# Seeding the inverse norms by logarithm and exponential on ScalarE in a pipelined recurrent attention kernel

## The chip, the cores and the metric

The kernel runs on the 8 cores of one Trainium2 chip. Each core works on one of 8 sequences and no core talks to another. The time is the device time of the slowest core in microseconds, as the median of several executions.

## The reference

```python
x = L0_attn_x                                  # (8, 512, 128)
xn = _layernorm(x)
s = _L0_attn_ref(xn, ...)                      # causal attention, 16 heads of 8, softmax, + bo
g = silu(_L0_ffn_ref(xn, ...))                 # six layers, below
x = x + s * g

for i in range(DEPTH):                         # DEPTH = 6
    x = attn_layer(shift_tokens(x), Wqkv[i], q_scale[i], k_scale[i], Wo[i]) + x
    x = ffn_layer(shift_tokens(x), ln_g[i], ln_b[i], W1[i], b1[i], W2[i], b2[i]) + x

# attn_layer: 16 heads of 64
q = l2norm(q) * qs ; k = l2norm(k) * ksc       # t / max(norm(t), 1e-12)
# rotary embedding with a position scale, then attention in windows of 32
# with one window of look-back, softmax, @ Wo
# ffn_layer: layer norm, @ W1, a * gelu(gate), @ W2
```

The change touches `l2norm`: for each token, 16 + 16 numbers 1/sqrt(sum of squares).

## The kernel before

Each core first does the single causal attention (up to about 106 us in the trace), then the six layers. A layer is cut into four tiles of 128 tokens, so there are 24 jobs, numbered n = 4 * layer + tile (`NJOBS`). Job n needs the result of job n - 4, the same tile a layer below. The jobs overlap: about four are in flight, each at another stage.

The order of the work is written out by hand. `TIMES` (L32) gives for each engine a list of parts (kind, index, time); `plan` (L66) adds `PERIOD * n` for job n and sorts, and each engine runs its parts in that order, waiting on semaphores for what it needs. The times do nothing but fix each engine's own order; those of different engines do not share an origin.

The parts of one job, with the lines that issue them:
- `proj` 0 to 5: TensorE multiplies the tile by a sixth of Wqkv into one of two PSUM banks (L714); 0, 1 are q, 2, 3 are k, 4, 5 are v. ScalarE squares q and k (L394) or copies v (L390). VectorE multiplies q and k by the rotary tables (L523); projection i waits for the square and the product of projection i - 2. POOL adds the two halves (`add`, L301).
- `squares`: VectorE sums the squares per head (L531), once for q and once for k.
- `norms` 0 to 11: VectorE forms 1/sqrt of these 128x32 sums: a lower bound (L539), a seed by an integer shift and a subtraction from a constant (L541, L546), then three Newton rounds of three steps (L549, L552, L554). Each step waits for the one before. POOL multiplies q and k by the result (`scale`, L309), after all twelve (`RN_STEPS`).
- `turn` 0 to 3: TensorE transposes q and k through one PSUM bank (L722), ScalarE copies each out (L404). POOL copies the tail of the preceding tile's keys (`tail`, L316).
- `score` 0, 1: TensorE (L736 mask, L743), VectorE maximum and subtraction (L567, L571), ScalarE Exp (L408). `sum`: VectorE sum and reciprocal (L576, L580), POOL scaling (L321). `turnp`: transpose (L754), ScalarE copy (L414). `pv`: L772, ScalarE copy (L419). `wo`: L780, VectorE residual (L587).
- feed-forward: `mean` L788 with two ScalarE reads (L424, L427), `var` L793 and L560, `rstd` on POOL (L294), `wide` L796 with L593 and L596 that give xn, `up` L806 with ScalarE Gelu (L435) and VectorE (L604), `down` L814 with VectorE's residual (L614), which frees the first projection of job n + 4.

ScalarE's table loads are placed by the compiler, each right ahead of the activation that needs it and behind that activation's waits.

In the full pipeline, TensorE's order in one period is as follows, with a the newest job, b the one before it, then c and d: proj0(a) turn0(b) var(d) proj1(a) turn1(b) turnp0(c) proj2(a) turn2(b) pv0(c) proj3(a) turnp1(c) wide(d) turn3(b) pv1(c) up(d) score0(b) wo(c) proj4(a) down(d) score1(b) proj5(a) mean(c).

VectorE does squares1, then wide(d), then all twelve `norms`, then score0(b), the feed-forward product, and only then the rotary product of projection 3.

Of the kernel before, what the change touches and what calls it, by code (L numbers as in the profile page):

```python
# [5 lines left out]
CORES, S, D = 8, 512, 128  # L6
TT = S // 128
DEPTH = 6
H = 16
# [24 lines left out]
        ("shift", 0, 81.14), ("wo", 0, 103.05), ("down", 0, 152.01),  # L34
    ],
    "pool": [
        ("tables", 0, -88.90), ("add", 0, -77.39), ("add", 1, -74.14), ("tail", 0, -74.06),
        ("scale", 0, -73.12), ("add", 2, -71.97), ("scale", 1, -63.83), ("scale", 2, -63.72),
        ("add", 3, -60.64), ("scale", 3, -55.86), ("sum", 0, -43.23), ("sum", 1, -38.30), ("rstd", 0, -23.35),
    ],  # L40
    "act": [
        ("proj", 0, 46.39), ("proj", 1, 50.87), ("proj", 2, 54.55), ("proj", 3, 57.78), ("proj", 4, 63.92),
        ("proj", 5, 64.86), ("turn", 0, 66.19), ("turn", 1, 70.12), ("turn", 2, 74.79), ("turn", 3, 79.08),
        ("score", 0, 80.00), ("score", 1, 84.89), ("turnp", 0, 90.23), ("pv", 0, 93.56), ("turnp", 1, 97.33),
        ("pv", 1, 97.56), ("mean", 0, 101.73), ("up", 0, 116.80),
    ],
    "dve": [
        ("proj", 0, -96.91), ("proj", 1, -94.20), ("squares", 0, -94.06), ("proj", 2, -92.56),
        ("squares", 1, -92.26), ("norms", 0, -90.83), ("norms", 1, -90.66), ("norms", 2, -90.41),
        ("norms", 3, -89.72), ("norms", 4, -89.65), ("norms", 5, -89.49), ("norms", 6, -89.09),  # L50
        ("norms", 7, -88.76), ("norms", 8, -87.60), ("norms", 9, -87.48), ("norms", 10, -85.49),
        ("norms", 11, -84.25), ("proj", 3, -81.18), ("score", 0, -63.82), ("sum", 0, -61.08),
        ("score", 1, -60.70), ("sum", 1, -58.83), ("wo", 0, -42.94), ("var", 0, -41.93), ("wide", 0, -35.83),
        ("up", 0, -26.81), ("down", 0, -24.35),
    ],
    "pe": [
        ("proj", 0, -67.16), ("proj", 1, -65.48), ("proj", 2, -63.77), ("proj", 3, -61.21), ("proj", 4, -52.03),
# [19 lines left out]
TABLES_UNIT = 20  # L77
X_SLOT = 20
K_LEAD = 4


NEWTON = 3
RN_STEPS = 3 + 3 * NEWTON
MAGIC = float(0x5f3759df)


def past(count):

    return max(count, 0)


def build(nc, x_in, table_in, ident_in, mask_in, wqkv1_in, wo1_in, bo_in, wattn_dram, wffn_dram, out):
# [3 lines left out]
    with ExitStack() as ctx:  # L96
        def sb(name, shape, dt=fp32):
            return ctx.enter_context(nc.sbuf_tensor(name, shape, dt))
# [795 lines left out]
```

## Time and profile before

| | us |
|---|---|
| median of 3 runs | 566.22 |
| lowest, highest | 565.77, 586.5 |
| the profiled execution | 566.5 |
| its span, slowest core | 564.7 |
| spans of the 8 cores | 559.8 to 564.7 |

The profile is one execution, seen on the slowest core. Engines are PE (TensorE matmul), PEld (TensorE weight load), DVE (VectorE), ACT (ScalarE), POOL (GpSimd). The span holds three parts: the first attention up to about 106 us, the 24 jobs, and the output. A busy share over the span averages over all three; the stretches and the timelines tell them apart. Matmuls are pipelined, so in a timeline their durations overlap; the chain of work shows what each adds.

### The profile page before, as it was taken

The page shows a single profiled execution, that of the slowest core. Times are in us where ns is not written, and L with a number is a line of the kernel's source. Part 1 is how long each engine was busy: PE and PEld are TensorE (multiplying, and loading weights), DVE is VectorE, ACT ScalarE, POOL GpSimd, SP SyncE. Part 2 cuts the span into 40 slices and gives each one's busy share as a digit, 9 for nine tenths or more (in the row PEclk, how much of TensorE's full clock was granted, in tenths as well). Part 3 has the DMA queues.
Part 4 walks back from the last instruction along what each step waited for, and adds up shares of the span by engine and source line. Part 5 has one row for each costly group of instructions (what it writes and reads, how often), then busy time and mean ns, then how long its engine had stood idle before and what let it go on. Part 6 is the DMA issues. An engine that isn't in the chain of part 4 may idle for free.

```text
span 564.7 us, 22437 instructions; the slowest of 8 cores (559.8 to 564.7 us)
## 1 busy us (share of the span) xinstructions
PE 513.7 (91%) x9052; PEld 373.6 (66%) x9052; DVE 463.7 (82%) x1088; ACT 352.1 (62%) x719; POOL 349.1 (62%) x362
## 2 busy tenths in 40 slices
PE   1889999767899999999999999999999999999884
PEld 1556656334677767777777777777777776777773
DVE  4577877457889998999999999899999999999433
ACT  1765554234386775867767677677676776776633
POOL 2266666266767865778667787577775776866310
PEclk9999999978899999999999999999999999999968
DMA  8300000221011141211412115121150211110100
GB/s 229 113 2 2 1 2 1 81 106 38 4 40 40 30 153 50 78 39 32 152 48 80 39 31 173 29 79 41 30 185 26 70 41 31 40 35 9 41 2 20
DMA packets 7318, 31.66 MB, mean 56 GB/s; under 512 B 1136, under 2 KB 2544, under 8 KB 6448
## 3 DMA queue, kind: packets, MB, share of 16 engines
q1 hardware_dynamic: 7216, 30.22, 17.5%
q8 instruction: 74, 1.21, 0.9%
q14 instruction: 28, 0.23, 0.1%
HBM read 18.16 MB, written 0.26 MB: 33 GB/s over the span
## 4 chain that ended last, share of the span: by engine, by line
PE 76%; issue 10%; DVE 8%; ACT 4%; DMA 1%; POOL 0%; DVEq 0%; ACTq 0%; POOLq 0%
PE pj L714 24%; PE tp L780 8%; PE fb L806 6%; PE tq L722 6%; PE so L743 5%; PE so L772 5%; PE so L655 4%; PE fb L814 3%; PE fb L655 3%; ACT sq L394 2%; PE tp L754 2%; PE so L736 2%; DVE xn L596 1%; PE tp L663 1%; PE tq L663 1%
## 5 line engine op out<-in xcount | busy, mean ns | idle before, releaser
L714 PE MATMUL pj<-wattn,x 128*128 128x512 f32 x288 | 157.1, 629 | 6.6 <-DVE rots L523 6.4
L309 POOL TENSOR_TENSOR rots<-rots,rn 128x512 f32<-128x512 f32 x96 | 99.3, 1045 | 55.8 <-DVE rn L554 55.8
L523 DVE TENSOR_TENSOR rots<-pj,ltable 128x1024 f32<-128x1024 f32 x96 | 117.0, 1220 | 16.1 <-ACT sq L394 7.8
L301 POOL TENSOR_TENSOR rots<-rots 128x512 f32<-128x512 f32 x96 | 122.6, 1277 | 7.2 <-DVE rots L523 6.1
L722 PEld LDWEIGHTS tq<-ident,rots 128*128 128x128 f32 x384 | 46.5, 143 | 41.0 <-issue 39.5
L278 POOL TENSOR_TENSOR p<-p,rinv 128x128 f32<-128x128 f32 (+3 forms) x64 | 46.2, 723 | 41.7 <-DVE rinv L498 40.9
L321 POOL TENSOR_TENSOR p<-p,rinv 128x512 f32<-128x512 f32 x48 | 50.2, 1045 | 33.0 <-DVE rinv L580 33.0
L394 ACT ACTIVATE sq<-pj 128x512 f32<-128x512 f32 x96 | 57.5, 598 | 19.4 <-PE pj L714 18.9
L531 DVE TENSOR_REDUCE n<-sq 128x16 f32<-128x1024 f32 x48 | 58.3, 1214 | 6.2 <-ACT sq L394 6.2
L722 PE MATMUL tq<-ident,rots 128*128 128x128 f32 x384 | 58.8, 276 | 2.6 <-issue 1.4
L772 PEld LDWEIGHTS so<-pT,vbuf 64*64 64x64 f32 x3072 | 51.1, 138 | 13.6 <-ACT pT L414 9.0
L772 PE MATMUL so<-pT,vbuf 64*64 64x32 f32 x3072 | 56.7, 223 | 3.6 <-ACT pT L414 1.4
L714 PEld LDWEIGHTS pj<-wattn,x 128*128 128x128 f32 x288 | 44.8, 195 | 16.8 <-issue 13.5
L419 ACT COPY oT<-so 128x512 f32<-128x512 f32 x48 | 28.1, 586 | 39.2 <-PE so L772 39.2
L780 PE MATMUL tp<-oT,wattn 128*128 128x128 f32 x384 | 51.0, 288 | 0.0
L780 PEld LDWEIGHTS tp<-oT,wattn 128*128 128x128 f32 x384 | 46.6, 198 | 2.2 <-issue 0.2
L806 PE MATMUL fb<-xn,wffn 128*114 128x128 f32 (+1 forms) x288 | 38.9, 287 | 5.4 <-DVE xn L596 5.1
L743 PE MATMUL so<-kT,qT 64*32 64x64 f32 x3072 | 41.0, 225 | 0.0
L424 ACT ACTIVATE xc<-fb 128x128 f32<-128x128 f32 x24 | 6.7, 278 | 53.0 <-PE fb L788 53.0
L806 PEld LDWEIGHTS fb<-xn,wffn 128*114 128x114 f32 (+1 forms) x288 | 34.0, 183 | 8.0 <-DVE xn L596 7.5
L571 DVE TENSOR_TENSOR p<-so,nmax 128x512 f32<-128x512 f32 x48 | 33.2, 692 | 5.3 <-DVE nmax L567 0.5
L743 PEld LDWEIGHTS so<-kT,qT 64*32 64x32 f32 x3072 | 37.6, 106 | 0.0
(118 smaller groups left out, 955.9 us busy)
## 6 DMA issues: line engine op xcount, KB each, us to landing
wattn<-in_wattn SPq DMA_DIRECT2D x6, 2176.0 KB, 11.7
vbuf<-vbuf SPq DMA_DIRECT2D x24, 384.0 KB, 3.5
wffn<-in_wffn SPq DMA_DIRECT2D x6, 537.5 KB, 5.3
vbuf<-vbuf SPq DMA_DIRECT2D x18, 128.0 KB, 3.5
table<-in_table SPq DMA_DIRECT2D x1, 512.0 KB, 13.7
xtok<-in_x SPq DMA_DIRECT2D x1, 256.0 KB, 3.8
sq<-in_wo SPq DMA_DIRECT2D x1, 256.0 KB, 4.6
out<-rots SPq DMA_DIRECT2D x2, 128.0 KB, 1.9
```

The source lines that it names most:

```text
L301: nc.gpsimd.tensor_tensor(own, own, other, ALU.add).then_inc(added, 1)
L309: nc.gpsimd.tensor_tensor(r3, r3, rn[:, n % 2, at:at + H // 2].unsqueeze(2).broadcast_to([128, H // 2, DH]), ALU.mult).then_inc(normed, 1)
L321: nc.gpsimd.tensor_tensor(p3, p3, rinv[:, U % F_RING, :].unsqueeze(2).broadcast_to([128, 8, 2 * W]), ALU.mult).then_inc(pn_ready, 1)
L394: nc.scalar.activation(sq[:, qkv, 512 * a:512 * a + 512], pj[:, a, :], ACT.Square).then_inc(sq_ready, 1)
L523: nc.vector.tensor_tensor(rots[:, qk::2, part].rearrange("p k (h d) -> p k h d", d=DH), src.unsqueeze(1).broadcast_to([128, 2, H // 2, DH] ...
L531: nc.vector.reduce_sum(n2[:, H * i:H * i + H], sq[:, i, :].rearrange("p (h d) -> p h d", d=DH), AX.X).then_inc(n2_ready, 1)
L714: mm(pj[:, i % 2, :], x[:, 128 * t:128 * t + 128], wattn[:, l % 2, 512 * i:512 * i + 512], start=True, stop=True).then_inc(proj_ready, 1)
L722: done = tr(tq[:, 0, 128 * i4:128 * i4 + 128], rot[:, qk, at:at + 128], ident[:, :])
L743: done = mm(sc[32 * c:32 * c + 32, r, at:at + 2 * W], qT[half, t, pair, W * win:W * win + W], kT[half, t, pair, W * win:W * win + 2 * W], ...
L772: done = mm(ob[64 * r:64 * r + 64, w, W * pair:W * pair + W], values[half, t, DH * h:DH * h + DH], pT[half, U % 2, 2 * r + pair // 4, pair ...
L780: done = mm(tp[:, 0, 0:128], wattn[:, l % 2, at:at + D], oT[:, n % 2, pair, :, :, :].rearrange("p a b c -> p (a b c)"), start=(pair == 0), ...
L806: done = mm(up_bank[j][0:rows, 128 * side:128 * side + 128], wffn[:, l % 2, first + FC * j:first + FC * j + rows], xn[:, :], start=True, s ...
```

## The change

The seed of the inverse norms is made on ScalarE as exp(-0.5 * ln(n2 * 2^16) + 8 * ln 2), and one Newton round follows on VectorE in place of three. So `norms` has four steps: the lower bound, then the three of one round. A new part `seed` on ScalarE holds the two activations, each 128x32; it waits for the lower bound, and the first step of the round waits for it.

ScalarE's table sets are loaded by hand by a helper `tables(name)`, which emits a load when the set is another than the last. It is called ahead of the waits of `seed`, `score` and `up`, at the start and ahead of the last Silu.

All five lists of `TIMES` are new. In the full pipeline TensorE's order becomes: proj0(a) turn1(b) proj1(a) mean(d) turn2(b) turnp0(c) proj2(a) var(d) pv0(c) proj3(a) turnp1(c) proj4(a) turn3(b) wide(d) pv1(c) up(d) score0(b) wo(c) down(d) proj5(a) turn0(a) score1(b).

VectorE's: proj0(a) sum1(c) proj1(a) var(d) proj2(a) squares0(a) squares1(a) wide(d) norms0(a) proj3(a) norms1(a) norms2(a) norms3(a) up(d) score0(b) wo(c) down(d) sum0(b) score1(b).

ScalarE's: proj0(a) turn1(b) score1(c) mean(d) proj1(a) turnp0(c) proj2(a) turn2(b) pv0(c) proj3(a) turnp1(c) proj4(a) turn3(b) pv1(c) seed(a) up(d) score0(b) proj5(a) turn0(a).

POOL's: sum1(c) tail(b) add1(a) rstd(d) add2(a) scale0(a) scale1(a) scale2(a) add3(a) sum0(b) scale3(a), then add0 of the next job.

```diff
--- before.py
+++ after.py
@@ -1,3 +1,5 @@
+import math
+
 import numpy as np
 from concourse import mybir
 from contextlib import ExitStack
@@ -31,34 +33,32 @@
 PERIOD = 18.48
 TIMES = {
     "sync": [
-        ("shift", 0, 81.14), ("wo", 0, 103.05), ("down", 0, 152.01),
+        ("shift", 0, 45.73), ("wo", 0, 68.05), ("down", 0, 162.07),
     ],
     "pool": [
-        ("tables", 0, -88.90), ("add", 0, -77.39), ("add", 1, -74.14), ("tail", 0, -74.06),
-        ("scale", 0, -73.12), ("add", 2, -71.97), ("scale", 1, -63.83), ("scale", 2, -63.72),
-        ("add", 3, -60.64), ("scale", 3, -55.86), ("sum", 0, -43.23), ("sum", 1, -38.30), ("rstd", 0, -23.35),
+        ("tables", 0, -100.62), ("add", 0, -74.43), ("add", 1, -71.85), ("add", 2, -65.66),
+        ("scale", 0, -62.73), ("scale", 1, -62.71), ("scale", 2, -62.00), ("add", 3, -61.30),
+        ("scale", 3, -57.95), ("tail", 0, -53.57), ("sum", 0, -40.73), ("sum", 1, -36.22), ("rstd", 0, -15.75),
     ],
     "act": [
-        ("proj", 0, 46.39), ("proj", 1, 50.87), ("proj", 2, 54.55), ("proj", 3, 57.78), ("proj", 4, 63.92),
-        ("proj", 5, 64.86), ("turn", 0, 66.19), ("turn", 1, 70.12), ("turn", 2, 74.79), ("turn", 3, 79.08),
-        ("score", 0, 80.00), ("score", 1, 84.89), ("turnp", 0, 90.23), ("pv", 0, 93.56), ("turnp", 1, 97.33),
-        ("pv", 1, 97.56), ("mean", 0, 101.73), ("up", 0, 116.80),
+        ("proj", 0, 8.37), ("proj", 1, 11.84), ("proj", 2, 13.44), ("proj", 3, 14.90), ("proj", 4, 17.56),
+        ("seed", 0, 19.39), ("proj", 5, 24.07), ("turn", 0, 25.77), ("turn", 1, 28.08), ("turn", 2, 32.97),
+        ("turn", 3, 36.60), ("score", 0, 40.70), ("score", 1, 48.23), ("turnp", 0, 49.95), ("pv", 0, 51.84),
+        ("turnp", 1, 52.09), ("pv", 1, 55.41), ("mean", 0, 67.02), ("up", 0, 75.02),
     ],
     "dve": [
-        ("proj", 0, -96.91), ("proj", 1, -94.20), ("squares", 0, -94.06), ("proj", 2, -92.56),
-        ("squares", 1, -92.26), ("norms", 0, -90.83), ("norms", 1, -90.66), ("norms", 2, -90.41),
-        ("norms", 3, -89.72), ("norms", 4, -89.65), ("norms", 5, -89.49), ("norms", 6, -89.09),
-        ("norms", 7, -88.76), ("norms", 8, -87.60), ("norms", 9, -87.48), ("norms", 10, -85.49),
-        ("norms", 11, -84.25), ("proj", 3, -81.18), ("score", 0, -63.82), ("sum", 0, -61.08),
-        ("score", 1, -60.70), ("sum", 1, -58.83), ("wo", 0, -42.94), ("var", 0, -41.93), ("wide", 0, -35.83),
-        ("up", 0, -26.81), ("down", 0, -24.35),
+        ("proj", 0, -107.00), ("proj", 1, -106.56), ("proj", 2, -104.18), ("squares", 0, -102.18),
+        ("squares", 1, -101.39), ("norms", 0, -97.96), ("proj", 3, -97.78), ("norms", 1, -97.45),
+        ("norms", 2, -97.45), ("norms", 3, -96.73), ("score", 0, -76.16), ("sum", 0, -74.11),
+        ("score", 1, -71.96), ("sum", 1, -69.69), ("wo", 0, -57.49), ("var", 0, -51.06), ("wide", 0, -42.66),
+        ("up", 0, -39.93), ("down", 0, -38.12),
     ],
     "pe": [
-        ("proj", 0, -67.16), ("proj", 1, -65.48), ("proj", 2, -63.77), ("proj", 3, -61.21), ("proj", 4, -52.03),
-        ("proj", 5, -49.81), ("turn", 0, -47.81), ("turn", 1, -45.49), ("turn", 2, -45.20), ("turn", 3, -41.46),
-        ("score", 0, -35.90), ("score", 1, -31.49), ("turnp", 0, -26.89), ("pv", 0, -26.11),
-        ("turnp", 1, -24.23), ("pv", 1, -22.70), ("wo", 0, -16.54), ("mean", 0, -12.19), ("var", 0, -10.85),
-        ("wide", 0, -4.59), ("up", 0, -0.35), ("down", 0, 4.07),
+        ("proj", 0, 28.19), ("proj", 1, 29.89), ("proj", 2, 33.70), ("proj", 3, 35.89), ("proj", 4, 36.52),
+        ("proj", 5, 44.40), ("turn", 0, 44.73), ("turn", 1, 47.79), ("turn", 2, 50.90), ("turn", 3, 55.58),
+        ("score", 0, 59.28), ("score", 1, 63.79), ("turnp", 0, 70.52), ("pv", 0, 72.45), ("turnp", 1, 72.95),
+        ("pv", 1, 76.14), ("wo", 0, 77.98), ("mean", 0, 85.87), ("var", 0, 89.97), ("wide", 0, 92.92),
+        ("up", 0, 94.89), ("down", 0, 99.18),
     ],
 }
 
@@ -80,8 +80,12 @@
 
 
 NEWTON = 3
-RN_STEPS = 3 + 3 * NEWTON
+RN_STEPS = 4
+LOG_LIFT = 16
 MAGIC = float(0x5f3759df)
+
+
+EXP_LN, GELU, SILU = "natural_log_exp_and_others", "gelu_and_others", "silu_and_others"
 
 
 def past(count):
@@ -132,6 +136,8 @@
         var = sb("var", [128, 1])
         rstd = sb("rstd", [128, 1])
         half_neg = sb("half_neg", [128, 1])
+        lift = sb("lift", [128, 1])
+        logs = sb("logs", [128, 2 * H])
 
         qT = sb("qT", [128, TT, PAIRS, 128])
         kT = sb("kT", [128, TT, PAIRS, W + 128])
@@ -188,9 +194,9 @@
          f_sa_ready, f_v_zeroed) = (sem("f_" + name) for name in (
              "ln_step normed x_turned x_ready projected act_copied kT_ready k_act k_dve scored max_ready exp_ready inverse_ready "
              "p_normed p_turned pT_ready values_ready o_copied y_ready sa_ready v_zeroed").split())
-        (lt_ready, proj_ready, sq_ready, prod_ready, v_ready, added, n2_ready, rn_step, normed, turned,
+        (lt_ready, proj_ready, sq_ready, prod_ready, v_ready, added, n2_ready, rn_step, log_ready, seeded, normed, turned,
          turn_out, tail_ready) = (sem(name) for name in (
-             "lt_ready proj_ready sq_ready prod_ready v_ready added n2_ready rn_step normed turned "
+             "lt_ready proj_ready sq_ready prod_ready v_ready added n2_ready rn_step log_ready seeded normed turned "
              "turn_out tail_ready").split())
         (sc_ready, mx_ready, shifted_ready, p_ready, sum_ready, ri_ready, pn_ready, tp_ready, pt_ready, pv_ready,
          o_ready, y_ready, x_attn) = (sem(name) for name in (
@@ -204,7 +210,7 @@
         g_ready, gated, out_turned, res_ready = sem("g_ready"), sem("gated"), sem("out_turned"), sem("res_ready")
 
         block = ctx.enter_context(nc.Block())
-        NZERO = 4
+        NZERO = 5
 
 
         head_mask = lambda u: bo[:, 1 + u // 4 + 4 * (u % 4):2 + u // 4 + 4 * (u % 4)]
@@ -255,7 +261,7 @@
         def _(pool):
 
             nc.gpsimd.memset(v1, 0.0).then_inc(f_v_zeroed, 1)
-            for a, value in ((mean_w[:, :], 1.0 / D), (half_neg[:, :], -0.5), (kT[:, 0, :, 0:W], 0.0)):
+            for a, value in ((mean_w[:, :], 1.0 / D), (half_neg[:, :], -0.5), (lift[:, :], 0.5 * LOG_LIFT * math.log(2.0)), (kT[:, 0, :, 0:W], 0.0)):
                 nc.gpsimd.memset(a, value).then_inc(zero_ready, 1)
             pool.wait_ge(const_in, NCONST)
             pool.wait_ge(zero_ready, 1)
@@ -323,6 +329,15 @@
 
         @block.scalar
         def _(act):
+            loaded = []
+
+            def tables(name):
+
+                if loaded != [name]:
+                    nc.scalar.preload_act_table_set(name)
+                    loaded[:] = [name]
+
+            tables(EXP_LN)
             act.wait_ge(const_in, NCONST)
             nc.scalar.copy(ident_b[:, :], ident[:, :]).then_inc(const_ready, 1)
             nc.scalar.copy(mask[:, :], maskf).then_inc(const_ready, 1)
@@ -393,6 +408,15 @@
                         act.wait_ge(n2_ready, past(2 * (n - 1) + qkv + 1))
                         nc.scalar.activation(sq[:, qkv, 512 * a:512 * a + 512], pj[:, a, :],
                                              ACT.Square).then_inc(sq_ready, 1)
+                elif kind == "seed":
+
+                    tables(EXP_LN)
+                    act.wait_ge(rn_step, RN_STEPS * n + 1)
+                    nc.scalar.activation(logs[:, :], n2[:, :], ACT.Ln, scale=float(2 ** LOG_LIFT)).then_inc(log_ready, 1)
+                    act.wait_ge(log_ready, n + 1)
+
+                    act.wait_ge(normed, past(4 * (n - 1)))
+                    nc.scalar.activation(rn[:, n % 2, :], logs[:, :], ACT.Exp, bias=lift[:, 0:1], scale=-0.5).then_inc(seeded, 1)
                 elif kind == "turn":
                     qk, a = i // 2, i % 2
 
@@ -404,6 +428,7 @@
                     nc.scalar.copy(dst, src).then_inc(turn_out, 1)
                 elif kind == "score":
                     U = UNITS * n + i
+                    tables(EXP_LN)
                     act.wait_ge(shifted_ready, U + 1)
                     nc.scalar.activation(p[:, U % F_RING, :], p[:, U % F_RING, :], ACT.Exp).then_inc(p_ready, 1)
                 elif kind == "turnp":
@@ -426,6 +451,7 @@
                     act.wait_ge(xn_ready, n)
                     nc.scalar.copy(xc[:, :], fb[:, 0, 0:128]).then_inc(xc_ready, 1)
                 elif kind == "up":
+                    tables(GELU)
                     act.wait_ge(wffn_in[l % 2], 16 * (l // 2 + 1))
 
                     act.wait_ge(hid_ready, 3 * n)
@@ -435,6 +461,7 @@
                         nc.scalar.activation(gate[0:rows, j, :], up_bank[j][0:rows, 0:128], ACT.Gelu,
                                              bias=wffn[0:rows, l % 2, VEC_AT + 6 + j:VEC_AT + 7 + j]).then_inc(gate_ready, 1)
 
+            tables(SILU)
             for c in range(2):
                 act.wait_ge(x_ffn, NJOBS - 2 + 2 * c)
                 for rows, later in HALVES:
@@ -532,25 +559,18 @@
                                          AX.X).then_inc(n2_ready, 1)
                 elif kind == "norms":
                     m2, y, tmp = n2[:, :], rn[:, n % 2, :], rtmp[:, :]
-
-                    dve.wait_ge(rn_step, RN_STEPS * n + i)
                     if i == 0:
                         dve.wait_ge(n2_ready, 2 * n + 2)
                         nc.vector.tensor_scalar(m2, m2, 1e-24, None, ALU.max).then_inc(rn_step, 1)
                     elif i == 1:
-                        nc.vector.tensor_scalar(tmp.bitcast(i32), m2.bitcast(i32), 1, None,
-                                                ALU.logical_shift_right).then_inc(rn_step, 1)
-                    elif i == 2:
-
-                        dve.wait_ge(normed, past(4 * (n - 1)))
-                        nc.vector.tensor_scalar(y.bitcast(i32), tmp.bitcast(i32), -1.0, MAGIC, ALU.mult,
-                                                ALU.add).then_inc(rn_step, 1)
-                    elif i % 3 == 0:
+                        dve.wait_ge(seeded, n + 1)
                         nc.vector.scalar_tensor_tensor(out=tmp, in0=y, scalar=-0.5, in1=y, op0=ALU.mult,
                                                        op1=ALU.mult).then_inc(rn_step, 1)
-                    elif i % 3 == 1:
+                    elif i == 2:
+                        dve.wait_ge(rn_step, RN_STEPS * n + 2)
                         nc.vector.tensor_tensor(tmp, tmp, m2, ALU.mult).then_inc(rn_step, 1)
                     else:
+                        dve.wait_ge(rn_step, RN_STEPS * n + 3)
                         nc.vector.scalar_tensor_tensor(out=y, in0=tmp, scalar=1.5, in1=y, op0=ALU.add,
                                                        op1=ALU.mult).then_inc(rn_step, 1)
                 elif kind == "var":
```

## Rows read from the trace of the kernel before

**Rows 1.** The page: busy time of the engines, and the granted TensorE clock in 40 slices.
```profile
PE 513.7 (91%) x9052; PEld 373.6 (66%) x9052; DVE 463.7 (82%) x1088; ACT 352.1 (62%) x719; POOL 349.1 (62%) x362
...
PEclk9999999978899999999999999999999999999968
```

**Rows 2.** Stretches: length, busy PE, PEld, DVE, ACT, POOL, clock, DMA share, GB/s.
```profile
106.90:124.20 17.30, 10.98 (x24) 4.60 (x24) 10.48 (x19) 5.22 (x9) 9.34 (x9) 0.80 0.47 152
...
297.60:315.00 17.40, 17.11 (x351) 13.04 (x350) 16.37 (x37) 12.48 (x24) 13.31 (x13) 1.00 0.22 65
...
540.40:564.70 24.30, 16.29 (x196) 14.04 (x189) 6.98 (x22) 8.18 (x17) 1.59 (x2) 0.71 0.04 12
```

**Rows 3.** The chain of work in one steady period: start, length, what.
```profile
285.23 0.97 issue
...
286.91 1.56 PE fb L806 x12
288.48 0.23 PE so L736 x8
288.71 0.66 PE so L743 x49
289.37 1.98 PE tp L780 x16
...
295.05 0.86 PE pj L714 x2
...
296.46 0.97 PE pj L714 x2
...
297.87 0.44 PE tp L754 x4
...
300.67 1.07 PE pj L714 x2
...
302.56 0.97 issue
```

**Rows 4.** TensorE's timeline in that period; in brackets the idle time before it.
```profile
286.91 1.56 PE L806 MATMUL fb<-xn,wffn 128*114 128x128 f32 x12 [0.22 <-DVE xn L596]
```

**Rows 5.** VectorE's timeline in that period: the first and last of 12 `norms`.
```profile
286.77 0.17 DVE L539 TENSOR_SCALAR n<-n 128x32 f32<-128x32 f32 x1
...
289.22 0.19 DVE L554 SCALAR_TENSOR_TENSOR rn<-rtmp,rn 128x32 f32<-128x32 f32 x1
...
290.81 0.86 DVE L604 SCALAR_TENSOR_TENSOR ffbuf<-fb,wffn,ffbuf 114x128 f32<-114x128 f32 x3
```

**Rows 6.** Groups by line on ScalarE: busy, mean ns, idle before and releaser.
```profile
L435 ACT ACT_TABLE_LOAD x23 | 29.5, 1283 | 11.9 <-PE fb L806 11.9
...
L408 ACT ACT_TABLE_LOAD x22 | 28.2, 1283 | 0.4
...
L424 ACT ACTIVATE xc<-fb 128x128 f32<-128x128 f32 x24 | 6.7, 278 | 53.0 <-PE fb L788 53.0
...
L335 ACT ACTIVATE vbuf<-sa,bo 128x512 f32<-128x512 f32 x8 | 5.6, 711 | 0.0
```

**Rows 7.** ScalarE's timeline in the steady period, around the Gelu.
```profile
286.75 0.59 ACT L419 COPY oT<-so 128x512 f32<-128x512 f32 x1 [0.59 <-PE so L772]
288.14 1.28 ACT L435 ACT_TABLE_LOAD   x1 [0.80 <-PE fb L806]
289.44 0.89 ACT L435 ACTIVATE ffbuf<-fb,wffn 114x128 f32<-114x128 f32 x3
```

**Rows 8.** The fill: TensorE's timeline, and last the chain of work at job 3.
```profile
117.64 3.75 PE L714 MATMUL pj<-wattn,x 128*128 128x512 f32 x4 [4.00 <-DVE rots L523]
...
133.27 0.30 PE L736 MATMUL so<-mask,ident_b 64*32 64x256 bf16 x8 [3.08 <-DVE p L571]
...
134.49 3.17 PE L714 MATMUL pj<-wattn,x 128*128 128x512 f32 x4
...
154.52 0.86 PE pj L714 x2
```

**Rows 9.** The drain: TensorE's timeline at the third `turn` of the last job.
```profile
525.59 0.63 PE L722 MATMUL tq<-ident,rots 128*128 128x128 f32 x4 [0.39 <-ACT qT L404]
```

## The prediction

> **What bounds the kernel now.** I read the engine shares of the page first. TensorE is busy 91% of the span, VectorE 82%, and the clock line shows full speed in all but the first and last stretches of the layers [rows 1]. A mean of 91% hides where the other 9% are, so the table of stretches comes next. In a period of the full pipeline TensorE is busy 17.11 of 17.40 us; in the first period of the layers 10.98 of 17.30 at a clock of 0.80; in the last 24.3 us it is busy 16.29 at 0.71 [rows 2]. The reader should see three regions with different limits: a middle where TensorE is full, and two edges where one or two jobs run alone and latency counts.
>
> For the middle I read the chain of work through one period. It repeats after 17.33 us (285.23 to 302.56) and is a string of TensorE groups, with one piece off TensorE: after the fourth projection ends at 301.74 comes a Square, a sum of squares, the two steps that give xn, and then the matmuls of the feed-forward, which start 2.50 us after that projection [rows 3]. TensorE has other work in most of that time; its timeline says that it idles 0.22 us there, released by xn [rows 4]. So 17.11 us of the period are TensorE's own work. Whatever VectorE saves, the middle cannot give more than those 0.22 us plus what a better order of matmuls gives.
>
> **What is removed.** The twelve steps of `norms` run from 286.77 to 289.41 in one steady job, 0.22 us each [rows 5]. Eight go: 8 x 0.22 = 1.76 us of VectorE per job. In the middle VectorE is behind TensorE, so this alone is worth nothing directly; it opens room for another order. At the edges the same steps lie on the path.
>
> **What is added.** `seed` brings a logarithm and an exponential of 128x32 on ScalarE and two handovers. The nearest row is the Square of 128x128, 278 ns; with an operand in memory the 128x512 multiplication takes 711 ns [rows 6]. So one of the two costs between nearly nothing and 0.71 us, the pair at most 1.42. Being nearest to the first row, and smaller, I take 0.6 us for the pair with its handovers. ScalarE is busy 12.4 of 17.4 us, so there is space [rows 2].
>
> **Table loads.** There are 23 loads for Gelu and 22 for Exp, 1.28 us each [rows 6]. In the new ScalarE order, a period has `seed`, `up`, `score` 0, `score` 1: logarithm and exponential share one set, so the switches stay two per job and their sum is unchanged. What moves is where they stand: today the load for Gelu comes after the wait for the `up` matmuls (0.80 us idle, load, then Gelu) [rows 7]; by hand it comes before that wait. Gelu starts straight behind its load in that timeline (288.14 + 1.28, then 289.44) [rows 7]. The Trainium skill (ScalarE: Activation LUTs, "What ACT_TABLE_LOAD costs") charges each switch 1283 ns plus a drain of about 1380 ns; by it one switch would be 2.66 us. The load agrees with this trace, the drain does not show in it; it is kept as a rival below.
>
> **What the new order does in the middle.** I laid the new TensorE order out by the durations of the chain: a projection 0.86, behind `var` 0.97, behind a `pv` group 1.07 and behind a score about as much, a transpose group 0.44, a score group 0.23 + 0.66, `wo` 1.98, `up` 1.56 [rows 3]. The same groups run once per job, so only neighbours matter. Today projection 1 follows `var` and takes 0.97; now it follows a transpose, 0.86. The other neighbours keep their price. That is 0.11 us, and the work becomes 17.0 us per period. Then the waits, each against the TensorE work that now covers it:
> - xn: the chain of 2.50 us from the end of projection 3 to `up`. Today `turnp` 1, `wide`, `turn` 3 and `pv` 1 cover it but for 0.22. Now projection 4 stands there too, 0.86 more: spare 0.64. The idle time should go.
> - `turnp` 0 to `pv` 0: projection 2 and `var`, 0.98 us, cover a ScalarE copy of 0.59 and its handovers: spare 0.3. Narrow.
> - `pv` 1 to `down`: on ScalarE the copy 0.59, the seed 0.6, the load 1.28, two Gelu groups 0.6 (three take 0.89), then VectorE 0.86, and 0.15 of handovers: 4.08 us [rows 5, 7]. TensorE covers it by `up` 1.56, score 0.89 and `wo` 1.98 = 4.43: spare 0.35. Narrow too, and the place where the seed is paid for if it is dear. Behind it wait `down`, then the residual on VectorE, and the projection of the job four later.
> - squares and norms to `scale`: with 1.76 us less on VectorE and the rest of `norms` behind projection 3's product, the first `scale` ends about 3 us before `turn` 0 wants it.
>
> So a full period should take 17.0 us in place of 17.33. Twenty of the 24 jobs run in full periods: 20 x 0.33 = 6.6; because two waits are narrow I count 6.0.
>
> **The fill.** TensorE waits 4.00 us for the last product of job 0, because VectorE does all twelve steps before it, then runs four matmuls at the lower clock, 3.75 us; it waits 3.08 us more at the second score of job 0, behind the norms of job 1, and again gets the lower clock, 3.17 us for four [rows 8]. The new VectorE order puts one step of the norms before projection 3's product and three after it. Laid out with the durations above, projection 5 of job 0 starts at 116.0 and not at 117.64, projection 0 of job 2 at 132.6 and not about 136.1, and projection 0 of job 3 at 147.2 and not at 154.52 [rows 8]. That is 7.3 us if nothing else waits; I take 5.5, since the lower clock can return. Of the clock the Trainium skill (TensorE: Matmul & The Clock Gate, "What's actually happening") says that there are two levels and that idleness brings the lower one; the trace agrees, four matmuls take 3.75 us behind the 4.00 us of idling, and two of the same take 0.86 in the middle. A rule that makes idleness dearer would give more than I count.
>
> **The drain.** The transposes of the last job share one bank of PSUM and wait for each copy, 0.39 us at the third [rows 9]. `turn` 0 now stands a period earlier, and the second score does not wait behind the Gelu load. My layout gives 2.3 us; I take 2.0.
>
> **Sum.** 6.0 + 5.5 + 2.0 = 13.5 us off the profiled execution, 566.5 (span 564.7 and 1.8 around it): 553.0. That execution lies 0.3 above the median of the runs, 566.22, so the forecast is 552.7 us. About 2% is what a measurement of this kernel can tell from no change: faster means below 554.9, slower above 577.5.
>
> **Rivals.**
> 1. Everything as laid out, 6.6 + 7.3 + 2.3 = 16.2, and the lower clock does not come back in the fill: 547 to 550 us. For it: the stalls removed are those that precede the slow matmuls. Against: a layout by hand leaves out every small wait. Chance 0.12.
> 2. Another wait takes the place of xn in the middle (`pv` 0 behind its copy, or the seed at 1.42 us, which makes the third chain 4.90 against 4.43). The period stays between 17.3 and 17.5, only the edges gain 7.5 us: 558.7, or 561.5 at 17.47. For it: two covers have only 0.3 us. Against: ScalarE has 5 us of free time per period. Chance 0.30.
> 3. The edges don't gain either, because the new order has the transposes of a job ahead of the next projection and TensorE stands there in the fill: 563 to 567. The change then does nothing measurable. Chance 0.10.
> 4. Slower: ScalarE reaches the Gelu late. Place: the queue `pv` 1 copy, seed, load, Gelu. With 0.35 us spare, each further us of delay is a us per period. A delay of 1.06 us undoes both gains (0.35 + 0.33 + 7.5/20); at 1.63 us it is slower by 2%, for instance 2 us of delay give 585. One seed pair at its upper bound is 0.8, not enough alone. Chance of over 2% slower 0.05. By the page's drain, 1.38 us on the one switch in this chain, the period would be 18.03 and the time 572.7: within 2%; its chance, 0.03, is inside that of no change.
>
> **How the numbers follow.** Forecast 552.7 with its own range 550 to 555, chance 0.40; rival 1 0.12; rivals 2, 3 and the drain 0.43; slower 0.05. The range of 8 in 10 reaches from rival 1 to the upper value of rival 2: 547 to 562.5. Faster by over 2%: 0.40 + 0.12 and a part of rival 2's lower side, 0.54. Within 2%: 0.41. Slower: 0.05.
>
> **What would show it.** Right: four `norms` steps per job; two activations of 0.2 to 0.3 us at `seed`; 23 + 22 or so table loads, the Gelu load without idle time before it; the chain repeating after 17.0 us with no 0.97 us piece that ends in xn; job 3's first projection near 149. Wrong: TensorE idle before `down` or `pv` 0 in every period; a period at 17.3 or more; an idle stretch of over 2 us before `turn` 0 of job 0 that costs the fill again.

## The result, and the profile after

The changed kernel takes 558.8 us (558.25 to 559.77) against 566.79 in the same comparison: ratio 0.9866, 95% interval 0.9849 to 0.9883. It is faster, by 1.3%; the forecast was 552.7, 2.4%. In some executions of any of these kernels the cores of one die show a lower granted clock and take some per cent longer; ratios here and below are of executions without that. The profiled execution took 559.3 us with a span of 557.5, on core 2; the cores lie between 549.3 and 557.5, further apart than before (559.8 to 564.7).

The page after, engine shares and clock, and the groups that answer to [rows 6] and to the wait for Gelu:

```profile
PE 510.7 (92%) x9052; PEld 377.5 (68%) x9052; DVE 433.3 (78%) x896; ACT 362.7 (65%) x767; POOL 348.1 (62%) x363
...
PEclk9999999979999998999999999999998999999966
...
L337 ACT ACT_TABLE_LOAD x47 | 60.3, 1283 | 1.6 <-PEq L907 0.7
...
L624 DVE SCALAR_TENSOR_TENSOR ffbuf<-fb,wffn,ffbuf 114x128 f32<-114x128 f32 (+1 forms) x72 | 20.8, 345 | 37.1 <-ACT ffbuf L461 37.1
```

VectorE has 192 instructions less (8 x 24) and is busy 30 us less; TensorE 3 us less. The table loads are 47, as before (23 + 22 + 2). VectorE's idle time of 37.1 us ahead of L624 is the wait for Gelu, 7.6 us before: the steps of the norms used to fill it.

The chain of work of the changed kernel, core 2 (start, length, what), at the first projection of job 3, of jobs 11 to 13, and of job 23:

```profile
148.03 1.05 PE pj L734 x2
...
278.40 1.50 PE fb L826 x12
...
280.59 2.08 issue
...
287.93 1.05 PE pj L734 x2
...
304.73 1.06 PE pj L734 x2
...
321.53 1.05 PE pj L734 x2
...
498.34 1.07 PE pj L734 x2
```

Three things are to be seen. The clean period is 16.80 us (287.93 to 304.73 to 321.53), 0.2 better than forecast and 0.53 better than the 17.33 of [rows 3]. Job 3 starts at 148.03 and not at the 154.52 of [rows 8]: the fill gave 6.5 us. And yet job 23 starts 350.3 us after job 3, while the chain of before has `504.53 0.86 PE pj L714 x2`, 350.0 us after 154.52. Twenty periods of 16.80 are 336.0, so 14.3 us are lost in the middle; before, 20 x 17.33 = 346.6 left 3.4. The whole gain of the middle, 10.6 us, was given back. The tail behind job 23's start went from 60.2 to 59.2. So the 7.2 us of span are 6.5 in the fill and 1.0 in the drain, less 0.3 lost in the middle.

Of the 14.3 us, 14.0 lie in four long periods, one per layer: jobs 6, 10, 14 and 18 take 19.9, 19.1, 21.4 and 20.8 us to the next. Two things happen there. First, TensorE's timeline of core 2, all lines with idle time that nothing in the profile releases, in the middle:

```profile
209.18 0.55 PE L792 MATMUL so<-pT,vbuf 64*64 64x32 f32 x22 [1.37 <-issue]
...
282.67 0.42 PE L763 MATMUL so<-kT,qT 64*32 64x64 f32 x21 [2.08 <-issue]
...
346.26 0.57 PE L792 MATMUL so<-pT,vbuf 64*64 64x32 f32 x22 [2.69 <-issue]
...
421.78 0.74 PE L792 MATMUL so<-pT,vbuf 64*64 64x32 f32 x17 [2.03 <-issue]
```

TensorE stops in the middle of a group, 8.2 us in sum. Core 4, the next slowest, has 8.7 us with a longest stop of 3.03. Before, core 0 had three such stops, 1.36, 0.37 and 0.48 us.

A stop can cost more than its own length. Behind the third the granted clock is 0.51, the lower level of 1.2 GHz, and a projection takes 2.00 us in the chain in place of 0.86. A row of stretches (length, busy PE, PEld, DVE, ACT, POOL, clock, DMA share, GB/s), then the chain:

```profile
346.70:350.10 3.40, 3.40 (x13) 1.92 (x8) 0.60 (x1) 1.56 (x3) 1.17 (x2) 0.51 0.96 242
```

```profile
346.83 2.00 PE pj L734 x2
```

That period is 4.62 us longer than a clean one, of which 2.69 are the stop and 1.93 the rest, without any VectorE step stretched in it. Behind the first and the fourth stop the clock falls too (0.50 and 0.51); behind the second it stays at 1.00, and that period is 2.3 longer with a stop of 2.08. SyncE's timeline shows what starts ahead of the second stop:

```profile
265.93 0.33 SPq L249 DMA_DIRECT2D wattn<-in_wattn  x1
...
269.46 0.63 SPq L252 DMA_DIRECT2D wffn<-in_wffn  x1
```

Both weight loads run together here, and the feed-forward load lands after 12.9 us, 5.3 before. Ahead of the first stop the attention load stands alone, issued at 195.65.

Second, one period in four is longer even on a core without stops there. VectorE's, POOL's and TensorE's timelines of core 0 in such a period:

```profile
205.55 2.27 DVE L616 TENSOR_SCALAR xn<-diag,wffn 128x128 f32<-128x128 f32 x1
...
205.39 2.35 POOL L276 TENSOR_TENSOR ltable<-table,wattn 128x1024 f32<-128x1024 f32 x1
...
207.88 1.57 PE L826 MATMUL fb<-xn,wffn 128*114 128x128 f32 x12 [1.54 <-DVE xn L616]
```

The step that gives xn takes 2.27 us in place of 0.35 and ends when POOL's table product of the next layer ends; TensorE idles 1.54 us. On core 0 this is so in all four layers of the middle, and the long periods are about 1.7 us longer: 18.4 to 18.5, and 20.0 where a stop is added. On core 2 the product fell on the first norms step twice, 2.48 us in the fill and 2.33 at 207.62 in place of 0.18, and on xn once, 2.13 us at 419.29; there the stops of TensorE hide most of it. The new POOL order had put `tables` into the gap ahead of the scalings, just where VectorE runs those two steps.

### The profile page after: what moved, and what is told of

Its sections match the earlier page's. It is cut to its first block, busy times and chain, and to the rows that moved or that the text cites. A ratio compares the mean times of both kernels' runs of the same rounds, so it can differ in the third digit from the quotient of the medians.

```text
span 557.5 us, 22270 instructions; the slowest of 8 cores (549.3 to 557.5 us)
## 1 busy us (share of the span) xinstructions
PE 510.7 (92%) x9052; PEld 377.5 (68%) x9052; DVE 433.3 (78%) x896; ACT 362.7 (65%) x767; POOL 348.1 (62%) x363
## 3 DMA queue, kind: packets, MB, share of 16 engines
q1 hardware_dynamic: 7216, 30.22, 18.4%
## 4 chain that ended last, share of the span: by engine, by line
PE 78%; issue 8%; DVE 5%; POOL 5%; ACT 2%; DMA 1%; POOLq 0%; ACTq 0%; DVEq 0%
PE pj L734 22%; PE so L792 8%; PE tp L800 7%; PE tq L742 7%; PE fb L826 6%; PE so L763 5%; PE so L675 4%; PE tp L774 4%; PE fb L834 3%; PE fb L675 3%; PE so L756 2%; POOL rots L307 2%; POOL rots L315 1%; PE tp L683 1%; PE tq L683 1%
## 5 line engine op out<-in xcount | busy, mean ns | idle before, releaser
L734 PE MATMUL pj<-wattn,x 128*128 128x512 f32 x288 | 155.7, 623 | 6.3 <-DVE rots L550 6.0
L315 POOL TENSOR_TENSOR rots<-rots,rn 128x512 f32<-128x512 f32 x96 | 98.1, 1042 | 63.6 <-DVE rn L574 63.5
L307 POOL TENSOR_TENSOR rots<-rots 128x512 f32<-128x512 f32 x96 | 122.4, 1276 | 18.4 <-DVE rots L550 18.2
L558 DVE TENSOR_REDUCE n<-sq 128x16 f32<-128x1024 f32 x48 | 56.2, 1210 | 3.7 <-ACT sq L409 3.7
L734 PEld LDWEIGHTS pj<-wattn,x 128*128 128x128 f32 x288 | 44.4, 194 | 15.6 <-issue 12.9
L624 DVE SCALAR_TENSOR_TENSOR ffbuf<-fb,wffn,ffbuf 114x128 f32<-114x128 f32 (+1 forms) x72 | 20.8, 345 | 37.1 <-ACT ffbuf L461 37.1
L800 PE MATMUL tp<-oT,wattn 128*128 128x128 f32 x384 | 49.4, 282 | 0.0
L433 ACT ACTIVATE p<-p 128x512 f32<-128x512 f32 x48 | 30.4, 633 | 28.3 <-DVE p L591 28.3
L800 PEld LDWEIGHTS tp<-oT,wattn 128*128 128x128 f32 x384 | 45.0, 193 | 2.2 <-issue 0.2
L826 PE MATMUL fb<-xn,wffn 128*114 128x128 f32 (+1 forms) x288 | 41.7, 300 | 0.8 <-DVE xn L616 0.8
## 6 DMA issues: line engine op xcount, KB each, us to landing
wffn<-in_wffn SPq DMA_DIRECT2D x6, 537.5 KB, 12.9
```

What stands on the lines that cost most here:

```text
L307: nc.gpsimd.tensor_tensor(own, own, other, ALU.add).then_inc(added, 1)
L315: nc.gpsimd.tensor_tensor(r3, r3, rn[:, n % 2, at:at + H // 2].unsqueeze(2).broadcast_to([128, H // 2, DH]), ALU.mult).then_inc(normed, 1)
L558: nc.vector.reduce_sum(n2[:, H * i:H * i + H], sq[:, i, :].rearrange("p (h d) -> p h d", d=DH), AX.X).then_inc(n2_ready, 1)
L734: mm(pj[:, i % 2, :], x[:, 128 * t:128 * t + 128], wattn[:, l % 2, 512 * i:512 * i + 512], start=True, stop=True).then_inc(proj_ready, 1)
L800: done = mm(tp[:, 0, 0:128], wattn[:, l % 2, at:at + D], oT[:, n % 2, pair, :, :, :].rearrange("p a b c -> p (a b c)"), start=(pair == 0), ...
L826: done = mm(up_bank[j][0:rows, 128 * side:128 * side + 128], wffn[:, l % 2, first + FC * j:first + FC * j + rows], xn[:, :], start=True, s ...
```

## The experiments

Ratios are to the kernel before, measured beside each run. Periods are read as above, from the starts of the first projections.

**Theory A, collision of the table product (rival B: it only delays the scalings).** One wait added:

```diff
                 if kind == "tables" and t == 0 and l:
+                    pool.wait_ge(rn_step, RN_STEPS * (n - 2) + 1)
                     layer_tables(l)
```

> The changed kernel, with one wait more: POOL starts the layer's rotary table product only after the first step of `norms` of that period has run. Theory A (VectorE's xn step and first norms step stand still while POOL's 2.35 us table product runs, in one period of four): the four periods of 18.5 us become 16.8 to 17.0, the xn and norms steps keep 0.35 and 0.18 us everywhere, and the time falls from 558.8 by 6 to 8 us, to about 552. Rival B (the table product only takes POOL's time ahead of the scalings, and they are late for TensorE): the product now starts later, so the long periods stay at 18.5 or more and the time does not fall.

Measured 556.99 us, ratio 0.9830 (0.9813 to 0.9848). Half of it came true. The xn step is short everywhere, by its line's durations (minimum, median, maximum) on core 2:

```profile
L617 DVE TENSOR_SCALAR xn<-diag,wffn x24: 345/346/348, 155.3 to 537.8; 128x128 f32<-128x128 f32 x24
```

The same holds on all eight cores. But the time fell by only 2 us, to 557 and not to about 552: on the slowest core, 7, TensorE stopped for 7.4 us in all in the middle, and these stops decided. The mechanism was shown, its price not yet.

**Theory C, the two loads together (rival D: any load does it).** Alone, with the table wait, and the reverse on the kernel before, where the line brings the loads together:

```diff
-        ("shift", 0, 45.73), ("wo", 0, 68.05), ("down", 0, 162.07),
+        ("shift", 0, 45.73), ("wo", 0, 68.05), ("down", 0, 117.01),
```

> The changed kernel, with only the place of the feed-forward weight load in SyncE's order moved back, so that it no longer starts 3.5 us behind the 2.2 MB attention weight load. Theory C (TensorE's pauses in the midst of a group of matmuls, 8.2 us in sum on the slowest core against 2.3 before, come from the two loads running together and delaying TensorE's instruction fetch): pauses fall to 2 to 4 us and the time to 553 to 555. Rival D (the pauses come with the attention load alone, at the faster pace of the stream): they stay near 8 us on the slowest core, and the time stays within 1 us of 558.8.

> Both edits of the last two together. If theories A and C hold and their losses are separate, the gains add up: 545 to 549 us. If the one hides the other, it is no faster than the better of the two.

```diff
-        ("shift", 0, 81.14), ("wo", 0, 103.05), ("down", 0, 152.01),
+        ("shift", 0, 81.14), ("wo", 0, 103.05), ("down", 0, 197.07),
```

> The kernel before the change, with only the feed-forward weight load moved in SyncE's order to right behind the attention weight load, as the changed kernel has it. Theory C: TensorE's pauses grow from 2.3 us to 5 to 8 on the slowest core, and the time from 566 to 569 to 572. Rival D: no change, within 1 us.

Measured: load apart 556.7 (ratio 0.9812, 0.9789 to 0.9835), which is faster than the changed kernel's 0.9866 but short of the 553 to 555 expected; both 552.76 (0.9756, 0.9740 to 0.9771), short of the 545 to 549 expected; the kernel before with the loads together 571.31 (1.0072, 1.0054 to 1.0090). All moved the way theory C says, and in the kernel before, the one line of SyncE's order makes it slower by 0.7%. On its core 4 the stops sum to 5.8 us; two of them stand behind the loads issued at 414.57 and 420.43:

```profile
423.57 1.13 PE L772 MATMUL so<-pT,vbuf 64*64 64x32 f32 x63 [0.51 <-issue]
...
430.33 0.65 PE L772 MATMUL so<-pT,vbuf 64*64 64x32 f32 x14 [2.40 <-issue]
```

Rival D is half right too: with the loads apart stops remain behind the attention load alone, 2.46, 1.59 and 1.48 us on core 7 of the kernel with both edits. That left the size of that load as the suspect.

**The load in quarters.** On top of both edits:

```diff
+            def load_attn(l, parts):
+                for c in parts:
+                    cols = slice(1024 * c, 1024 * c + 1024 if c < 3 else WCOLS)
+                    sp.dma_start(wattn[:, l % 2, cols], ...).then_inc(wattn_in[l % 2], 16)
...
                 if kind == "shift":
...
+                    if n >= TT - 1 and (n - (TT - 1)) % TT < 3 and ...:
+                        load_attn((n - (TT - 1)) // TT + 2, [(n - (TT - 1)) % TT])
...
                     sp.wait_ge(y_ready, n + 1)
-                    sp.dma_start(wattn[:, l % 2, :], ...)
+                    load_attn(l + 2, [3])
```

> The kernel with both earlier edits (552.8 us), and the 2.2 MB attention weight load of each layer cut into four loads, of which three are issued one, two and three periods ahead, as soon as their quarter of the weights is free. Theory C, taken further (what delays TensorE's instruction fetch is a long queue of weight packets at once): the pauses that are left, 4 to 6 us on the slowest core, fall to 1 or 2, and the time to 546 to 549. Rival D (pauses come with any load, whatever its size): four loads make as many or more pauses, 551 to 555.

Measured 544.9 us (544.73 to 545.25), ratio 0.9626 (0.9611 to 0.9641): faster than both kernels and better than expected. No core has a stop of TensorE in the middle any more, and the cores agree. Spans and clock by core, the longest and the shortest:

```profile
core 2: 542.9 us, clock 0.979
...
core 6: 540.8 us, clock 0.978
```

TensorE's timeline, the first projections of two jobs in a row, 16.80 us apart:

```profile
248.31 1.13 PE L742 MATMUL pj<-wattn,x 128*128 128x512 f32 x2
...
265.11 1.13 PE L742 MATMUL pj<-wattn,x 128*128 128x512 f32 x2
```

The quarter loads land after 5.5 to 6.2 us each, the whole one took 12. On core 2 the first four for a later layer are issued at 164.9, 181.1, 195.2 and 198.6 us, where the whole load is issued at 193.5 in the kernel with both edits (its core 2). So one part starts 29 us earlier and one 12; the other two start 2 and 5 us later, not "one, two and three periods ahead" as the expectation has it. Size and start changed together, and the runs don't tell them apart.

**What a stop is.** The traces hold the packets that bring TensorE's instructions, 16 KB each. One of the changed kernel, core 2, in the 0.1 us from 343.90 on (packets, MB, share of 16 engines):

```profile
q8 instruction: 1, 0.02, 66.8%
```

The share makes it 1.07 us long; it starts at 343.95. The stop at 346.26 ends 1.24 us after this packet has landed. The other three stops of that core end 1.51, 1.25 and 1.30 us after the end of such a packet. TensorE's queue has 74 such packets, and the trace has 18890 instructions of TensorE, 255 for each. Counted in these, 5052, 8123, 10684 and 13756 stand ahead of the four stops, which is a multiple of 256 between each two, to within one. In the traces of all thirteen kernels 174 stops of 0.3 us and more stand between 150 and 505 us, on all cores. Every one has the same remainder by 256, to within three, and every one ends 0.8 to 1.7 us behind an instruction packet. So a stop is TensorE waiting for its next block of instructions. That the packet comes late because of the weight packets is shown by the runs that changed the loads alone.

**The price of the collision.** The added wait of theory A taken out of the kernel in quarters again:

> The kernel with the load in quarters (544.9 us, no pauses of TensorE left), with the added wait ahead of POOL's table product taken out again. Where no pause hides it, theory A says what the collision of the table product with VectorE's xn or first norms step costs: four periods of 18.5 in place of 16.8 us and 0.3 in the fill, 7 us, so 551.5 to 552.5. If the small gain of 1.8 us that the same wait brought to the changed kernel were its true worth, the time would be 546.5 to 547.

Measured 554.21, ratio 0.9783 (0.9742 to 0.9824) against 0.9626: 0.0157 x 566.6 = 8.9 us, where 7 were expected; by the two intervals it lies between 5.7 and 12. The long periods are 18.5 us, 1.7 more than the clean ones, four times, and on six cores one or two of them are 19.9 to 20.0. On core 3, the slowest, the lower clock follows the idle time there, and `up` takes 2.82 us in the chain in place of 1.50:

```profile
209.31 2.82 PE fb L833 x12
```

On core 2 the collision comes back as it was:

```profile
207.28 2.28 DVE L623 TENSOR_SCALAR xn<-diag,wffn 128x128 f32<-128x128 f32 x1
...
207.12 2.35 POOL L283 TENSOR_TENSOR ltable<-table,wattn 128x1024 f32<-128x1024 f32 x1
```

So the 1.8 us that the same wait gave to the changed kernel was the price as seen past the stops of the slowest core, not the price.

The wait does not take all collisions away. In the kernel in quarters the product falls on the first step of the Newton round in each layer of the middle; VectorE's timeline of core 3, where POOL's product runs from 207.20 to 209.57:

```profile
207.04 1.22 DVE L558 TENSOR_TENSOR rots<-pj,ltable 128x1024 f32<-128x1024 f32 x1
208.57 1.05 DVE L575 SCALAR_TENSOR_TENSOR rtmp<-rn 128x32 f32<-128x32 f32 x1 [0.32 <-ACT rn L427]
```

The Newton step takes 1.05 us in place of 0.19, at a place where the period stays 16.8. The rotary product beside it keeps its 1.22.

**The same quarters on the kernel before:**

> The kernel before the change with only its attention weight load cut into the same four loads over three periods. Theory C: its few pauses, 2.3 us on the slowest core, go, and the time falls by 2 to 3 us, to 563 to 565. It tells how much of the fastest version's gain the old kernel could have had from the same edit.

Ratio 0.9965 (0.9937 to 0.9994), 2.0 us, as expected. The quarters alone don't bring the old kernel to 544.9.

**Seed or order.** The new seed with the old lists (norms at the old places, `seed` at 60.94 in ScalarE's list), and the new lists with the old twelve steps, without `seed` and with the table loads still by hand:

```diff
-        ("norms", 0, -97.96), ("proj", 3, -97.78), ("norms", 1, -97.45), ...
+        ("norms", 0, -97.96), ("proj", 3, -97.78), ("norms", 1, -97.45), ("norms", 2, -97.40), ... ("norms", 11, -96.95),
```

> The seed by logarithm and exponential, the single Newton round and the table loads by hand, but the order of the kernel before. Theory E (in the middle TensorE sets the pace, so less VectorE work alone is worth nothing there): the period stays between 17.1 and 17.3 us, and only the norms chain of the fill gives 1 to 2 us: 561 to 565. Rival F (the eight steps removed are the gain): the period falls to 16.8 and the time to about 556.

> The changed kernel's order and table loads, but the old inverse norms on VectorE: the integer seed and three Newton rounds, twelve steps, of which eleven stand where the new ones stood; no seed on ScalarE. Theory E (the order is the gain): the period stays at 16.8 to 17.0 us, the fill is 1 to 3 us longer, and the time 559 to 563. Rival F: the period goes back to 17.3 or more and the time to 566.

Measured: seed alone 563.51, ratio 0.9959 (0.9945 to 0.9974); order alone 564.8, ratio 0.9967 (0.9951 to 0.9984), a little above the 559 to 563 expected. First projections in a row, of the seed alone and then of the order alone:

```profile
238.25 1.12 PE L734 MATMUL pj<-wattn,x 128*128 128x512 f32 x2
...
255.66 1.13 PE L734 MATMUL pj<-wattn,x 128*128 128x512 f32 x2
...
273.00 1.13 PE L734 MATMUL pj<-wattn,x 128*128 128x512 f32 x2
```

```profile
241.40 1.12 PE L741 MATMUL pj<-wattn,x 128*128 128x512 f32 x2
...
258.19 1.13 PE L741 MATMUL pj<-wattn,x 128*128 128x512 f32 x2
```

The seed alone leaves the period at 17.3 to 17.4; the order alone brings it to 16.79, with three Newton rounds on VectorE. The eight steps removed buy nothing in a clean period of the middle. The order alone keeps the long periods, 18.1 to 20.7 us, so its 0.5 us per period is lost again. In the fill it is the other way: job 3 starts at 151.8 to 154.5 on the eight cores before, at 152.9 to 155.7 with the order alone, at about 146.5 to 151.5 with the seed alone, and at 146.1 to 148.0 with both.

**How much the seed may cost on ScalarE.** The logarithm three times, on the kernel with both edits:

> The kernel with both earlier edits, and the logarithm of the seed run three times in place of once, which adds about 0.53 us to ScalarE ahead of the load for Gelu. If the queue copy, seed, load, Gelu has about 0.15 us to spare ahead of `down`, as the changed kernel's trace looks (VectorE's product ends 0.15 us before `down` starts), the period grows by 0.4 us and the time by 7 to 9 us, to 560 to 562. If there is more cover, as the 0.35 us of the prediction, it grows by 0.2 and 4 us; if the seed is not on the path at all, nothing changes.

Ratio 0.9951 (0.9932 to 0.9970) against 0.9756: 11 us, more than the 7 to 9 expected. TensorE's and ScalarE's timelines:

```profile
235.39 1.13 PE L738 MATMUL pj<-wattn,x 128*128 128x512 f32 x2
...
249.67 0.94 PE L838 MATMUL fb<-ffbuf,wffn 114*128 114x128 f32 x6 [0.28 <-DVE ffbuf L628]
...
252.73 1.13 PE L738 MATMUL pj<-wattn,x 128*128 128x512 f32 x2
```

```profile
245.84 0.50 ACT L419 ACTIVATE logs<-n 128x32 f32<-128x32 f32 x2
...
246.72 1.28 ACT L338 ACT_TABLE_LOAD   x1
```

The row of x2 holds the two added logarithms. 0.53 us more on ScalarE (245.84 to 246.37) make the period 17.34 in place of 16.80: all of it arrives, 20 x 0.54 = 10.8 us. There is nothing to spare in this queue.

**The table loads by hand.** The load for Gelu behind the wait for `up`, on the kernel in quarters:

```diff
-                    tables(GELU)
...
                     act.wait_ge(hid_ready, 3 * n)
+                    act.wait_ge(up_ready, 2 * n + 1)
+                    tables(GELU)
```

> The kernel with the load in quarters, with the hand-written load for Gelu moved behind the wait for the first `up` matmuls, where the compiler had put it. In the new order ScalarE comes from the seed 0.2 us after those matmuls, so the load finds its wait fulfilled: no change in the middle, 544.5 to 546. If loading ahead of the wait is a part of the gain, the period grows by 0.3 us and the time by 6.

Ratio 0.9651 (0.9610 to 0.9691) against 0.9626: 1.4 us by the centres, inside the interval. The period stays 16.8. In the drain the load does wait, as at job 22 in ScalarE's timeline of core 2:

```profile
528.16 1.28 ACT L345 ACT_TABLE_LOAD   x1 [1.43 <-PE fb L835]
```

The tail of core 0 is 60.2 us with it and 59.3 without.

## Why the prediction was right or wrong

The range held the time and the direction was right; the forecast gained 13.5 us of which 8 came. The time lies near the range's upper end, which stood for a rival whose reason did not come.

*"Whatever VectorE saves, the middle cannot give more than those 0.22 us plus what a better order of matmuls gives."* Right, and shown by both halves: seed alone 17.3 to 17.4, order alone 16.79.

*"So a full period should take 17.0 us in place of 17.33"*, and of the 6.6 *"I count 6.0"*. The period was mis-sized to the safe side, 16.80. The sum failed: net it was -0.3. The step that failed is in "what the new order does in the middle": it weighed TensorE's, VectorE's and ScalarE's lists wait by wait, and never laid POOL's `tables` or SyncE's `down` against them, though both had moved. On the slowest core 14.3 us were lost in the middle: 8.2 of them stops (2.2 before, so 6.0 more), and 6.1 the rest, most of it the lower clock behind three of the stops. On a core with few stops, as core 0, the collisions are the loss, about 1.7 us each, with 1.54 us of idle TensorE for the one shown. With both taken away the kernel takes 544.9 us.

The fill, *"7.3 us if nothing else waits; I take 5.5"*: 6.5 on the slowest cores. Projection 5 of job 0 started at 115.8 and not 117.64, laid out at 116.0; job 2 at 132.5, laid out at 132.6:

```profile
115.80 2.05 PE L734 MATMUL pj<-wattn,x 128*128 128x512 f32 x2 [2.59 <-DVE rots L550]
...
132.52 1.13 PE L734 MATMUL pj<-wattn,x 128*128 128x512 f32 x2
```

The idle stretch ahead is 2.59 us, not 4.00, and the second one, 3.08 us at the score, is gone. The lower clock still comes behind the first (granted 0.50 from 114.5 to 121.3 on core 2), but not again before job 3, and the mean granted clock of the fill is 0.93 (104 to 150) where it was 0.87 (104 to 156).

The drain, *"I take 2.0"*: 1.0. The term was mis-sized; which wait took the other half stays open.

*"0.6 us for the pair with its handovers"*: 0.61, from 298.04 to the load at 298.65. The *"spare 0.35"* of the chain from `pv` 1 to `down` was wrong: none. VectorE's product ends 0.15 us before `down` starts, and the run with the longer seed shows that the delay reaches TensorE in full. ScalarE's 5 us of free time per period, the argument against rival 2, didn't help, as the place in its queue decides. ScalarE's and VectorE's timelines of the changed kernel:

```profile
298.04 0.23 ACT L415 ACTIVATE logs<-n 128x32 f32<-128x32 f32 x1
298.31 0.32 ACT L419 ACTIVATE rn<-logs,lift 128x32 f32<-128x32 f32 x1
298.65 1.28 ACT L337 ACT_TABLE_LOAD   x1
299.94 0.88 ACT L461 ACTIVATE ffbuf<-fb,wffn 114x128 f32<-114x128 f32 x3
...
300.68 0.87 DVE L624 SCALAR_TENSOR_TENSOR ffbuf<-fb,wffn,ffbuf 114x128 f32<-114x128 f32 x3 [1.37 <-ACT ffbuf L461]
```

The load follows the seed by 0.02 us and Gelu follows the load by 0.01: no drain, so the dearer switch of the rival did not come. Had it, the 1.38 us that the Trainium skill (ScalarE: Activation LUTs, "What ACT_TABLE_LOAD costs") gives for the drain would have come through whole, by an estimate from that figure 20 x 1.38 = 28 us and a slower kernel; the rival's price, made with 0.35 to spare, was too low.

*Rival 2* named 558.7, which is what was measured, but for another reason: a period of 17.3 to 17.5 with only the edges gained. The period was gained, and lost again at places that no rival named. The agreement is chance. *Rivals 1, 3 and 4* did not come.

What stays open: the period is 0.2 us shorter than the prediction's sum of durations; `up` takes 1.50 in the new chain and 1.56 in the old, the rest was not traced. It is also open how much of the quarters' gain comes from their size and how much from their earlier start.

## What to carry to other kernels

When an order is set anew, every part that moved is to be laid against every other engine, the rare ones most of all: an operation of once in four periods and a load of once per layer took back all that the frequent parts had gained in the middle. Cut a large background load into pieces as early as its buffer allows, also when its own landing time is hidden. And price a loss on a version where nothing else decides the slowest core: the same wait was worth 2 us in one kernel and 9 in another.

## What the runs showed of the hardware

A small VectorE step of 0.35 us took 2.27 while a POOL product of 2.35 us over SBUF ran, and ended with it. Not every VectorE instruction is held up: the rotary product, which reads PSUM and SBUF, keeps its 1.22 us beside the same POOL product. The Trainium skill (SBUF — State Buffer, "SBUF: two separate sides") has it that VectorE and GpSimd share a port pair as an exclusive lock, held for a whole instruction, so that the loser fully blocks; on VectorE's side it names instructions with two SBUF inputs or in a two-port mode. The traces agree, with 2.27 against 0.35 us for the xn step and 1.05 against 0.19 for a Newton step with two SBUF inputs.

With a load of 2.2 MB under way TensorE stopped in the midst of matmul groups, up to 3.03 us at a time (core 4), and with the same bytes in four loads, begun up to 29 us earlier, it did not. A stop can bring the lower clock with it: the stretch of 3.40 us behind the longest one of core 2 has a granted clock of 0.51. During that core's longest stop the queues of the changed kernel show (342 to 347 us):

```profile
q1 hardware_dynamic: 155, 1.41, 92.3%
q8 instruction: 1, 0.02, 1.3%
```

Data packets fill 92% of the 16 engines' time, and one instruction packet gets through. The Trainium skill (Runtime: NRT & Kernel Launch, "Instruction fetch mechanics") says that each engine's instructions arrive in blocks of 16 KiB by a DMA queue of their own and that the cost is mostly hidden; packets of that size stand on the instruction queue here, the stops stand 256 instructions or a multiple apart, and in this kernel the cost was not hidden, at 8.2 us on the slowest core.
